# Relative scores in scratch by query, second buffers for v and residual input, probabilities scaled first on GpSimd

### What does this kernel compute?

```python
# 1. attention with relative positions, 16 heads of 32, and a global term
h = layernorm(x); q, k, v = heads(h @ W.T + b)
scores = (q @ k.T + einsum('bhqd,qkd->bhqk', q, rel_emb[clip(dist)])) / sqrt(32)
local  = softmax(scores) @ v
glob   = (elu(q) + 1) @ M / ((elu(q) + 1) @ z + 1e-6)
x = x + (gate * local + (1 - gate) * glob) @ Wo.T + bo
# 2. context of 722 rows a batch
x = x + gelu(layernorm(x) @ ctx.T) @ ctx
# 3. eight experts, top 2
x = x + moe(layernorm(x))
```

### What was edited?

The relative scores lie in scratch as (partition, query, head, key) instead of (head, partition, query, key): the read-out of PSUM writes in that order, a store is one stretch a partition, and a batch is loaded by one transfer instead of four. v and the residual input get a second buffer each, and their loads are issued a step earlier. On GpSimd the scaling of probabilities comes first in a step and the bias add last, a batch ahead. On ScalarE two exponentials instead of three stand ahead of the copy of xnt. Some semaphores are merged.

```diff
-        rel_d = dram("rel_scratch", (HP, P, T * T))
+        rel_d = dram("rel_scratch", (P, T * HP * T))
...
-        rs = sb("rs", [P, NS, HP, QS * T])
+        rs = sb("rs", [P, NS, QS, HP, T])
...
-                    sp.dma_start(rel_d[:, :, n * QS * T:(n + 1) * QS * T].rearrange("h p f -> p h f"),
-                                 rs[:, n % NS, :, :]).then_inc(st[n % NS], DMA)
+                    sp.dma_start(rel_d[:, n * QS * HP * T:(n + 1) * QS * HP * T],
+                                 rs[:, n % NS].rearrange("p q h k -> p (q h k)")).then_inc(st[n % NS], DMA)
...
-                copy(rs[:, n % NS, hs, o:o + QB * T], pr[:, hs, 0:QB * T]).then_inc(ok, 1)
+                copy(rs[:, n % NS, o:o + QB, hs, :],
+                     pr[:, hs, 0:QB * T].rearrange("p h (q k) -> p q h k", q=QB)).then_inc(ok, 1)
...
                 def load_rel(b):
                     if after(b, 1):
                         sp.wait_ge(add_ok, HG * b)
-                    for n in range(HP):
-                        heads = row(rel_d[n].rearrange("(o b) f -> b o f", b=B), b)
-                        sp.dma_start(rel[:, n * HG:(n + 1) * HG, :],
-                                     heads.rearrange("o (q k) -> q o k", q=T)).then_inc(ld_rel, DMA)
+                    heads = row(rel_d.rearrange("(o b) f -> b o f", b=B), b)
+                    sp.dma_start(rel.rearrange("q o h k -> q o (h k)"),
+                                 heads.rearrange("o (q f) -> q o f", q=T)).then_inc(ld_rel, DMA)
...
-                def load_v(b):
-                    if after(b, 1):
-                        sp.wait_ge(pv_ok, b)
-                    sp.dma_start(vt[:], row(v_d, b)).then_inc(ld_v, DMA)
+                def load_v(b, par):
+                    if after(b, 2):
+                        sp.wait_ge(pv_ok, b - 1)
+                    sp.dma_start(vt[par][:], row(v_d, b)).then_inc(ld_v[par], DMA)
...
-                def load_x(b):
-                    if after(b, 1):
-                        sp.wait_ge(x1_ok, b)
-                    sp.dma_start(xin[:], row(x, b)).then_inc(ld_x, DMA)
+                def load_x(b, par):
+                    if after(b, 2):
+                        sp.wait_ge(x1_ok, b - 1)
+                    sp.dma_start(xin[par][:], row(x, b)).then_inc(ld_x[par], DMA)
...
-                                    (store_x2, i - 1), (load_v, i + 2), (load_mem, i + 2),
-                                    (lambda b: load_cn(b, 1 - par), i + 1), (load_x, i + 2)):
+                                    (store_x2, i - 1), (load_next_v, i + 3), (load_mem, i + 2),
+                                    (lambda b: load_cn(b, 1 - par), i + 1), (load_next, i + 3)):
...
             def _(pool):
+                def residual(b, par):
+                    pool.wait_ge(ld_x[par], turn(b, par))
+                    nc.gpsimd.tensor_tensor(xin[par][:], xin[par][:], bo_row[:], ALU.add).then_inc(xb_ok, 1)
+
                 def step(i, par):
-                    b = i + 1
-                    if there(b):
-                        pool.wait_ge(ld_x, DMA * (b + 1))
-                        nc.gpsimd.tensor_tensor(xin[:], xin[:], bo_row[:], ALU.add).then_inc(xb_ok, 1)
                     b = i + 2
                     if there(b):
-                        pool.wait_ge(rsum_ok, b + 1)
+                        pool.wait_ge(rsum_ok, 2 * (b + 1))
...
                     for n in early(i):
                         if n % 2:
                             weights.low(nc.gpsimd, n)
+                    b = i + 2
+                    if there(b):
+                        residual(b, par)
...
                         act.wait_ge(nmax_ok, b + 1)
-                        exp(range(3))
+                        exp(range(2))
...
-                        exp(range(3, NH)).then_inc(exp_ok, 1)
+                        exp(range(2, NH)).then_inc(exp_ok, 1)
...
-                            nc.vector.tensor_tensor(sc[:, h, :].rearrange("q h k -> q (h k)"), p_s[n][0:T, 0:HP * T],
-                                                    rel[:, h, :].rearrange("q h k -> q (h k)"), ALU.add).then_inc(add_ok, 1)
+                            nc.vector.tensor_tensor(sc[:, h, :], p_s[n][0:T, 0:HG * T].rearrange("q (o k) -> q o k", o=HG),
+                                                    rel[:, :, n, :], ALU.add).then_inc(add_ok, 1)
```

More of the change, by code:

```diff
@@ L493, in __init__ @@
         self.wo_raw = pair[:, 0:HG * D].rearrange("p (n d) -> p n d", d=D)
-        self.rel, self.sc = (pair[0:T, n * NH * T:(n + 1) * NH * T].rearrange("q (h k) -> q h k", h=NH) for n in (0, 1))
+        self.rel = pair[0:T, 0:NH * T].rearrange("q (o h k) -> q o h k", o=HG, h=HP)
+        self.sc = pair[0:T, NH * T:2 * NH * T].rearrange("q (h k) -> q h k", h=NH)
         self.nmax, self.sums, self.rsum = sb("nmax", [T, NH]), sb("sums", [T, NH]), sb("rsum", [T, NH])
@@ L497, in __init__ @@
             sem("p3_" + n) for n in ("ld_wo", "ld_qk", "ld_rel", "wohi_ok", "wolo_ok"))
-        self.qk_ok, self.add_ok, self.max_ok, self.nmax_ok, self.exp_ok, self.rec_ok, self.rsum_ok, self.prob_ok = (
-            sem("p3_" + n) for n in ("qk_ok", "add_ok", "max_ok", "nmax_ok", "exp_ok", "rec_ok", "rsum_ok", "prob_ok"))
+        self.qk_ok, self.add_ok, self.max_ok, self.nmax_ok, self.exp_ok, self.rsum_ok, self.prob_ok = (
+            sem("p3_" + n) for n in ("qk_ok", "add_ok", "max_ok", "nmax_ok", "exp_ok", "rsum_ok", "prob_ok"))
     def load_wo(self, sp, wo_t):
@@ L513, in load_rel @@
         sp.wait_ge(self.wolo_ok, 1)
-        for n in range(HP):
-            heads = rel_d[n].rearrange("(o b) f -> b o f", b=B)[0]
-            sp.dma_start(self.rel[:, n * HG:(n + 1) * HG, :],
-                         heads.rearrange("o (q k) -> q o k", q=T)).then_inc(self.ld_rel, DMA)
+        heads = rel_d.rearrange("(o b) f -> b o f", b=B)[0]
+        sp.dma_start(self.rel.rearrange("q o h k -> q o (h k)"),
+                     heads.rearrange("o (q f) -> q o f", q=T)).then_inc(self.ld_rel, DMA)
     def scores(self, pe, qt, kt, bank):
@@ L528, in add @@
     def add(self, dve, bank):
-        dve.wait_ge(self.ld_rel, HG * DMA)
+        dve.wait_ge(self.ld_rel, DMA)
         for n in range(HG):
@@ L532, in add @@
             dve.wait_ge(self.qk_ok, n + 1)
-            self.nc.vector.tensor_tensor(self.sc[:, h, :].rearrange("q h k -> q (h k)"), bank[0:T, n, 0:HP * T],
-                                         self.rel[:, h, :].rearrange("q h k -> q (h k)"), ALU.add).then_inc(self.add_ok, 1)
+            self.nc.vector.tensor_tensor(self.sc[:, h, :], bank[0:T, n, 0:HG * T].rearrange("q (o k) -> q o k", o=HG),
+                                         self.rel[:, :, n, :], ALU.add).then_inc(self.add_ok, 1)
     def peak(self, dve):
@@ L551, in over_sum @@
         dve.wait_ge(self.exp_ok, 1)
-        self.nc.vector.reciprocal(self.rsum[:], self.sums[:]).then_inc(self.rec_ok, 1)
-        dve.wait_ge(self.rec_ok, 1)
+        self.nc.vector.reciprocal(self.rsum[:], self.sums[:]).then_inc(self.rsum_ok, 1)
+        dve.wait_ge(self.rsum_ok, 1)
         self.nc.vector.tensor_scalar(self.rsum[:], self.rsum[:], self.gate[0:T, 2:3], None, ALU.mult).then_inc(self.rsum_ok, 1)
     def probabilities(self, pool):
-        pool.wait_ge(self.rsum_ok, 1)
+        pool.wait_ge(self.rsum_ok, 2)
         for n in range(HG):
@@ L1098, in _ @@
                         sp.dma_start(first["memt"].rearrange("p g t -> p (g t)"), mem_d[0]).then_inc(sem("p3_ld_mem"), DMA)
-                        sp.dma_start(first["xin"], x[0]).then_inc(sem("p3_ld_x"), DMA)
+                        sp.dma_start(first["xin"], x[0]).then_inc(sem("p3_ld_x0"), DMA)
                         sp.wait_ge(st_v[0], DMA)
-                        sp.dma_start(first["vt"], v_d[0]).then_inc(sem("p3_ld_v"), DMA)
+                        sp.dma_start(first["vt"], v_d[0]).then_inc(sem("p3_ld_v0"), DMA)
                     if t == 17:
@@ L1109, in read_out @@
                 hs = slice(half * HALF, (half + 1) * HALF)
-                n, o = e // (QS // QB), e % (QS // QB) * QB * T
+                n, o = e // (QS // QB), e % (QS // QB) * QB
                 eng.wait_ge(r_ok, e + 1)
@@ L1244, in phase_mix @@
         bo_row = sb("bo_row", [T, D])
-        qt, kt, vt, memt, xin = (first[n] for n in ("qt", "kt", "vt", "memt", "xin"))
+        qt, kt, memt = (first[n] for n in ("qt", "kt", "memt"))
+        vt = [first["vt"], sb("vt1", [T, D])]
+        xin = [first["xin"], sb("xin1", [T, D])]
         rel, sc, nmax, sums, rsum = lead.rel, lead.sc, lead.nmax, lead.sums, lead.rsum
@@ L1271, in phase_mix @@
         g0 = token_group(0)
-        ld_bo, ld_qk, ld_rel, ld_v, ld_mem, ld_x = (
-            s3("ld_" + n) for n in ("bo", "qk", "rel", "v", "mem", "x"))
-        ld_ct, ld_cn = ([s3(f"ld_{n}{m}") for m in range(2)] for n in ("ct", "cn"))
+        ld_qk, ld_rel, ld_mem = (
+            s3("ld_" + n) for n in ("qk", "rel", "mem"))
+        ld_bo = s3("ld_wo")
```

(38 more changed lines are left out.)

### What did one profiled run look like?

How to read it: one execution, slowest core, us unless ns; L and a number is a source line. 1 busy time by engine, 2 the same in 40 slices (tenths; PEclk the granted TensorE clock), 3 DMA queues, 4 the chain that set the end, 5 groups by cost and what they waited for, 6 DMA issues and landing times. The chain is left out here.

```text
span 1599.5 us, 27130 instructions
## 1 busy us (share of the span) xinstructions
PE 1499.5 (94%) x9291; PEld 1111.2 (69%) x9291; DVE 811.1 (51%) x1507; ACT 766.9 (48%) x2048; POOL 224.4 (14%) x306
## 2 busy tenths in 40 slices
PE   4999999995998999999999989899999999999998
PEld 4888887874555555555555545788888788888887
DVE  5767655554444444444444445565455454544444
ACT  3646563333776666666666663442322322223232
POOL 1000000002332222222223323310000000000000
PEclk9999998997999999999999999999999999999999
DMA  5444527986787888877777886412020100201010
GB/s 151 159 150 141 186 103 257 365 287 192 240 253 247 261 261 257 259 254 247 247 247 247 257 286 191 141 49 73 1 80 1 61 20 1 80 0 67 0 41 14
DMA packets 170328, 254.79 MB, mean 159 GB/s; under 512 B 60482, under 2 KB 89282, under 8 KB 170254
## 3 DMA queue, kind: packets, MB, share of 16 engines
q1 hardware_dynamic: 170254, 253.80, 49.1%
HBM read 187.41 MB, written 66.36 MB: 159 GB/s over the span
## 5 line engine op out<-in xcount | busy, mean ns | idle before, releaser
L1862 ACT ACTIVATE p_h_hi<-p_ph,p_b_col 128x512 fp32r<-128x512 f32 (+2 forms) x112 | 72.1, 643 | 295.7 <-PE p_ph L61 295.6
L1435 ACT ACTIVATE p_rel_sc<-p_rel_sc,p_nmax 100x100 f32<-100x100 f32 x496 | 179.9, 365 | 40.5 <-DVE p_nmax L1516 40.5
L1925 DVE SCALAR_TENSOR_TENSOR arena<-p_po,p_gts,arena 128x512 f32<-128x512 f32 x180 | 134.9, 750 | 112.9 <-PE p_po L61 112.3
L1684 PE MATMUL p_px<-p_cn,p_gt 128*100 128x512 f32 (+1 forms) x384 | 182.3, 612 | 0.1
L59 PE MATMUL p_ph<-p_xnt_hi,p_w_lo 128*128 128x512 f32 (+2 forms) x448 | 168.6, 376 | 7.2 <-PEq L1319 4.2
L1660 PE MATMUL p_pup<-p_ct,p_xnt 128*100 128x360 f32 (+1 forms) x512 | 164.3, 473 | 9.2 <-ACT p_xnt L1463 7.2
L60 PE MATMUL p_ph<-p_xnt_lo,p_w_hi 128*128 128x512 f32 (+2 forms) x448 | 165.8, 370 | 0.0
L61 PE MATMUL p_ph<-p_xnt_hi,p_w_hi 128*128 128x512 f32 (+2 forms) x448 | 165.7, 370 | 0.0
L59 PE MATMUL p_po<-p_w_hi,p_h_lo 128*128 128x512 f32 x400 | 156.8, 392 | 2.1 <-DVE p_h_lo L1899 2.1
L60 PE MATMUL p_po<-p_w_lo,p_h_hi 128*128 128x512 f32 x400 | 155.8, 390 | 0.0
L61 PE MATMUL p_po<-p_w_hi,p_h_hi 128*128 128x512 f32 x400 | 155.8, 390 | 0.0
(11 more groups left out here) (237 smaller groups left out, 2927.6 us busy)
## 6 DMA issues: line engine op xcount, KB each, us to landing
p_ct<-in_ctx_t SPq DMA_DIRECT2D x32, 1444.0 KB, 7.7
p_cn<-in_ctx_n SPq DMA_DIRECT2D x32, 1280.0 KB
rel_scratch<-p_rs SPq DMA_DIRECT2D x10, 2000.0 KB, 8.4
p_rel_sc<-rel_scratch SPq DMA_DIRECT2D x128, 156.2 KB
p_w_raw<-in_w SPq DMA_DIRECT2D x32, 256.0 KB, 2.9
p_xt<-in_x SPq DMA_DIRECT2D x8, 800.0 KB
xn_scratch<-p_xn SPq DMA_DIRECT2D x8, 800.0 KB
q_scratch<-p_q SPq DMA_DIRECT2D x8, 800.0 KB, 3.6
```

Of the source, the lines that this page charges most:

```text
L1435: last = nc.scalar.activation(sc[:, h, :], sc[:, h, :], ACT.Exp, bias=nmax[:, h:h + 1], scale=SCALE, accum_out=sums[:, h:h + 1])
L1684: last = nc.tensor.matmul(p_x2[0:T, :], gt[0:r, c, :], cn[par][0:r, c, :], start=c == 0, stop=c == CC - 1)
L1862: nc.scalar.activation(h_hi[:, slot(e, j), 0:n], p_h[j][:, 0:n], ACT.Gelu, bias=bias)
L1925: nc.vector.scalar_tensor_tensor(out=dst, in0=p_o[u % 3][:], scalar=gts[g.par][:, t, e:e + 1], in1=acc[:, t, :], op0=ALU.mult, op1=ALU.add ...
```

### What were the times without the change?

| | before |
|---|---|
| median of 3 runs | 1604.32 us |
| profiled execution: its time | 1601.29 us |
| its span | 1599.5 us |
| TensorE (PE) busy | 1499.5 us, 94% |
| VectorE (DVE) busy | 811.1 us, 51% |
| ScalarE (ACT) busy | 766.9 us, 48% |
| GpSimd (POOL) busy | 224.4 us, 14% |
| DMA | 170328 packets, 254.79 MB, 60482 of them under 512 B |
| mean granted TensorE clock | 0.977 |

### What happened to the run time?

The edit cost 1.9% of the run time.

The change made the kernel slower: 1637.16 us (median of 4 runs, 1631.25 to 1639.44) against 1605.1 us, a ratio of 1.0191 with a 95% interval of 1.0151 to 1.0232. The forecast was 1568 us.

The account below looks back on a forecast made before the run. The prediction took TensorE to bound the mixing stage: 1604 us less 36 for waits, less 3 for the single load, plus 3 given back to the exponential ring, about 1568 us; eight in ten between 1555 and 1584.

Parts of the forecast that it names:

- bound by TensorE: Interleaved attention, context mixing and softmax of three batches, about 370 to 1000 us: TensorE sets the pace, about 19.2 us a batch.
- waits of 22.2 us on GpSimd's probabilities, 5.0 us on v and 4.3 us ahead of the up matmuls: The only sizeable TensorE waits between 400 and 900 us; the last mostly for ScalarE's copy of xnt.
- Scaling the probabilities first, a second v buffer and an earlier copy of xnt: In attention and mixing, these remove or shorten TensorE's waits: 1.2 us of 19.2 a batch, 36 us over 30 batches.
- One load with pieces four times as long: Relative-score load in the mixing stage: eases the issuing queue, held 9.88 us; perhaps 3 us gained at the first batches.
- The relation stage: Full of TensorE work beside a DMA share near 1.0, with stores of the same bytes: no change.
- strided read-outs: Read-outs of 1198 and 1007 ns become strided by head, at about the same cost.
- A ring of exponentials: Exponentials, table load, gelu and DVE adds limit next once TensorE is dense: 17.5 us a batch against 18.0; some 3 us return.
- the worst case: Read-outs between blocks of the single score bank take twice 1.2 us, costing 24 us; exponentials hold batches at 19: about 1610.

### Why was the prediction wrong?

**The main cause.** The change made the kernel slower because it loads each batch's relative scores by one transfer of 625 KB instead of four, in a stage (attention and context mixing) that was paced by the transfers and not by TensorE. A batch went from 19.1 to 20.4 us and the kernel from 1605.1 to 1637.16 us. The new layout of these scores in scratch, with its one load, gave 1640.29 us alone; everything but the layout gave 1602.73 us; the new layout with four loads in pieces as short as before gave 1603.3 us. That the transfers set the pace was shown by loading the last 82 context rows of each batch (164 KB) as 80 and 2 rows, and nothing else: the kernel before went from 1604.81 to 1556.72 us (ratio 0.9703). The account that fits is that these 82 rows go over only two of the 16 transfer engines, which were then never idle: before the change there was no moment with fewer than two pieces in flight, and exactly two were in flight 4.9% of the time, 0.3% once the rows were split.

**The forecast took the stage as bound by TensorE, with waits of 22.2 us on GpSimd's probabilities, 5.0 us on v and 4.3 us ahead of the up matmuls to be won.** This is the step that failed. The waits were read rightly, and so was that GpSimd sat on the residual input. Why the residual input was late was not asked: the transfers were behind. The forecast had no term for the transfers in this stage. Their mean share there, 0.81, looks like headroom, but it is a mean over 16 engines and says nothing about the busiest two. The sign was in the profile: the engine that issues the transfers was held 9.2 us at the four loads of relative scores and 3.6 us at the residual input, in one batch of 19 us.

**Scaling the probabilities first, a second v buffer and an earlier copy of xnt were to give 1.2 us of 19.2 in a batch, 36 us over all.** The aimed-at waits went, others came in their place, and the time stayed. TensorE's waits on GpSimd and v fell to zero, and with these parts alone it waited 19.6 us for k and 23.3 us for ScalarE's copy of xnt instead, between 400 and 900 us; the time was 1602.73 us, ratio 0.9997 (0.9978 to 1.0017). In this stage, paced by transfers, the earlier start only reached the next late load. Nor was the order needed once the transfers flowed: with the context rows split, the old order had no wait for the probabilities either.

**One load with pieces four times as long was to ease the queue and win 3 us at the start, with TensorE otherwise not waiting for it.** The sign was wrong, and by itself it cost the 32 to 36 us. With the new places in scratch but four transfers of 400 B pieces the kernel took 1603.3 us (ratio 0.9991), with four transfers of 1600 B pieces 1612.99 us (1.005), with one transfer 1640.29 us (1.0205). So most of it lies in the single transfer and a fourth of it in the longer pieces. The pieces fell from 170328 to 127128, but the transfer engines' work did not: a DMA share of 0.81 over 16 engines and 19.1 us is 248 us a batch before, and 0.77 over 20.4 us is 251 us after. The median 2888 B piece of the context load, next in line, took 136 ns instead of 115, and back to 116 with four transfers. By these medians (an estimate) that is where the saving in pieces went: 1600 pieces of 24 ns became 400 of 67 ns, 12 us of engine time less in a batch, while the 512 context pieces of 2888 B took 21 ns more each, 11 us.

The rules for kernel authors in the Trainium skill, "DMA: Bandwidth & Descriptors", advise to coalesce many small transfers into one large transfer, and name 64 KB as the size under which overhead dominates. The four here were of 156 KB each, above that, and merging them did not help: one of 625 KB was slower by about 26 us over the kernel than four with the same pieces. With the context rows split, the changed kernel with its one transfer took 1555.3 us and the old one with four 1556.72 us, so no cost of the one transfer shows there; the two differ in the rest of the change as well.

**The relation stage was not to change, and its strided read-outs to cost about the same.** Right: 1199 and 1005 ns against 1198 and 1007, and 1603.3 us for the kernel with stores and read-outs in the new layout but four short-piece loads.

**A ring of exponentials at 17.5 us a batch was to be next, against 18.0 for TensorE, giving some 3 us back; the worst case was 1610 us.** The changed kernel never came near that pace. With the context rows split a batch takes 17.4 to 17.6 us, so TensorE's own 18.0 us was estimated somewhat high. The 3 us to be given back were not tested. The worst case named the read-outs and was short by 27 us, since no term of it had the transfers in it; its own terms, 24 us more for read-outs and 0.2 us less in each of 30 batches, come to about 1620 us and not 1610.

**What stays open.** Why one transfer of 625 KB costs more than four of 156 KB. One guess is that after a single issue the lightly loaded engines get the next context load earlier and run beside the busy pair; the slower context pieces would fit this, but the trace doesn't say which engine moved a piece, and no run separated it from the way the pieces are ordered in one transfer. That it is two engines that carry the 82 rows is inferred from the counts in flight and the gain from the split; no run cut the 82 rows in two without also spreading them. The granted clock moved too, between 400 and 900 us: 0.99 before, 0.97 after, 0.94 with the layout alone, and the down matmuls took 610, 643 and 656 ns. No run separates what this adds to the slowdown from what the later loads cost.

### What carries over to other kernels?

Before costing a wait, follow it to its end: where an input lands late on one engine because the transfers are behind, giving that engine something else to do first moves the wait, and the time stays, as it did here (1602.73 us). Look for the busiest transfer engine, not for the mean share: long issue times in the timeline and moments with only two pieces in flight were the signs here, and a row count of 82 was the likely cause. Loading 80 rows and 2 rows was worth 3.0%, more than the whole change was forecast to bring.

### What did the runs show of the hardware?

Exactly two transfer pieces were in flight 4.9% of the time while the last 82 context rows were one load, and 0.3% once they were 80 and 2. The other loads have 100 or 128 rows, and the counts piled up at 10 to 11 (18% of the time) and at 16 to 17 (40%). The Trainium skill, "DMA: Bandwidth & Descriptors", section "Why a DMA increments its semaphore by 16 and not by 1", gives ten engines for 100 rows and 16 for 128, and its rule comes to two for 82; the pile at two went with the split, and the piles at 10 and 16 stand in all eight traces.

One transfer of 625 KB instead of four of 156 KB, with the same 1600 B pieces, made the kernel about 1.5% slower (1640.29 against 1612.99 us, each beside its own runs of before: 1.0205 and 1.005) in the kernel with the 82 rows as one load. Longer pieces did not help either: four transfers of 1600 B pieces took 1612.99 us, of 400 B pieces 1603.3 us, though there are four times as many of the short ones.
